# Reordering the second pair's routing in a two-pair mixture-of-experts kernel: step 4 before the table's turning, the plain part's transfer later, logits on both row halves

### What is the reference?

```python
x = x + _L0_conv_ref(_ln_c(x), ...)            # covariance gate
t = _to_tokens(x)
t = t + _L0_ffn_ref(_ln_t(t), ...)
# _L0_ffn_ref:
logits = jnp.einsum('bsd,de->bse', x, gate_w) + gate_b
probs = jax.nn.softmax(logits, axis=-1)
top_probs, top_idx = jax.lax.top_k(probs, 2)
top_probs = top_probs / jnp.sum(top_probs, axis=-1, keepdims=True)
dispatch = jnp.sum(jax.nn.one_hot(top_idx, n_experts) * top_probs[..., None], axis=-2)
h1 = jnp.einsum('bsd,edh->bseh', x, w1)
h2 = jnp.einsum('bsd,edh->bseh', x, w2)
hidden = jax.nn.silu(h1) * h2
expert_out = jnp.einsum('bseh,eho->bseo', hidden, w3)
out = jnp.einsum('bseo,bse->bso', expert_out, dispatch)
```

### What was edited?

- TensorE: the second pair's four logits products go alternately to the upper and lower half of the rows and into two banks (6 and 7), as the first pair's do, instead of all to the upper half and bank 7. VectorE reads them with two additions instead of one.
- All three plain steps use bank 6, where steps 0 and 1 had used bank 6 and step 2 bank 7; each waits until the one before was copied.
- TensorE's order after the second logits: step 3, plain projection 1, step 4, turning of the second table, plain projection 2, step 5. ScalarE's and GpSimd's lists follow: GpSimd scales step 4 before it weighs the second pair's routing.
- SyncE reads the second table's parts for steps 8, 9 and 10 with 11 first, then the first table's plain part (steps 0 to 2), then steps 12 to 15. The plain part had stood before steps 10 and 11.
- GpSimd scales steps 10 and 11 before the plain weighings, and step 12 and 13 between and after them.
- The last accumulator goes from its bank in four copies of 128 columns instead of two of 256, and each turning waits for its own piece.

```diff
-        def logits_psum(c, j):
-            at = (bank[6 + j % 2][:, j // 2 * E:(j // 2 + 1) * E], bank[7][:, j * E:(j + 1) * E])
-            return at[c]
+        def logits_psum(j):
+            return bank[6 + j % 2][:, j // 2 * E:(j // 2 + 1) * E]
...
-        def plain_psum(n):
-            return bank[6 + n // 2]
+        plain_psum = bank[6]
...
             read_table(0, range(EP - PLAIN))
-            read_table(1, (0, 1))
+            read_table(1, (0, 1, 2))
             read_table(0, (EP - PLAIN,))
-            read_table(1, (2, 3))
+            read_table(1, (3,))
...
@@ GpSimd
             scale(3)
+            scale(4)
             weights(1)
-            for n in range(4, EP):
+            for n in range(5, EP):
                 scale(n)
-            scale(8)
-            scale(9)
+            for n in range(EP, 12):
+                scale(n)
             weigh(0)
             weigh(1)
-            scale(10)
             add(1)
+            scale(12)
             weigh(2)
-            scale(11)
             add(2)
-            scale(12)
+            scale(13)
...
-            for n in range(13, STEPS):
+            for n in range(14, STEPS):
                 scale(n)
@@ ScalarE
             silu(2)
-            keep_plain(1)
             share(1)
             silu(3)
+            keep_plain(1)
+            silu(4)
             keep_dispatch(1)
             keep_plain(2)
-            silu(4)
             silu(5)
...
-            for own, kept in zip(columns, (acc_left, acc_right)):
-                nc.scalar.activation(acc[:, 1, own], acc_psum[1][:, own], ACT.Copy).then_inc(kept, 1)
+            for j in range(J):
+                own = slice(j * P, (j + 1) * P)
+                nc.scalar.activation(acc[:, 1, own], acc_psum[1][:, own], ACT.Copy).then_inc(acc_pieces, 1)
@@ TensorE
                 else:
+                    pe.wait_ge(y_kept, 1)
                     pe.wait_ge(dT_kept, 1)
                     pe.wait_ge(xst_kept, 1)
...
-                    part = halves[j % 2] if c == 0 else halves[0]
-                    last = nc.tensor.matmul(logits_psum(c, j), xst[part, c, j * P:(j + 1) * P], gw[part, :], start=True, stop=True)
+                    part = halves[j % 2]
+                    last = nc.tensor.matmul(logits_psum(j), xst[part, c, j * P:(j + 1) * P], gw[part, :], start=True, stop=True)
...
-                if n == 0:
-                    pe.wait_ge(logits_kept, 1)
-                elif n < PLAIN - 1:
+                if n < 2:
+                    pe.wait_ge(logits_kept, n + 1)
+                if n:
                     pe.wait_ge(y_kept, n)
-                else:
-                    pe.wait_ge(logits_kept, 2)
-                    pe.wait_ge(dT_kept, PAIRS)
...
             logits(1)
+            expand(3)
             project_plain(1)
-            expand(3)
+            expand(4)
             transpose_dispatch(1)
             project_plain(2)
-            expand(4)
             expand(5)
```

More of the change, by code:

```diff
@@ L193, in build @@
         y_made, y_kept, weighed, summed = sem("y_made"), sem("y_kept"), sem("weighed"), sem("summed")
-        projected, acc_kept, acc_left, acc_right, acc_T, last_left, last_right = sem("projected"), sem("acc_kept"), sem("acc_left"), sem("acc_right"), sem("acc_T"), sem("last_left"), sem("last_right")
+        projected, acc_kept, acc_pieces, acc_T, last_left, last_right = sem("projected"), sem("acc_kept"), sem("acc_pieces"), sem("acc_T"), sem("last_left"), sem("last_right")
         o_half, o_made, o_left, o_right = sem("o_half"), sem("o_made"), sem("o_left"), sem("o_right")
@@ L436, in keep_plain @@
                 act.wait_ge(y_made, n + 1)
-                nc.scalar.activation(y_buf[:, n, :], plain_psum(n)[:, :], ACT.Copy).then_inc(y_kept, 1)
+                nc.scalar.activation(y_buf[:, n, :], plain_psum[:, :], ACT.Copy).then_inc(y_kept, 1)
             def silu(n):
@@ L613, in search @@
                 dve.wait_ge(gb_in, 16)
[L614 to L617, removed]
-                else:
-                    last = nc.vector.tensor_tensor(lg[:, c], bank[7][:, 0:J * E].rearrange("p (j e) -> p j e", e=E),
-                                                   gb[:].unsqueeze(1).broadcast_to([P, J, E]), ALU.add)
+                for i in range(2):
+                    last = nc.vector.tensor_tensor(lg[:, c, i::2, :], bank[6 + i][:, 0:J // 2 * E].rearrange("p (j e) -> p j e", e=E),
+                                                   gb[:].unsqueeze(1).broadcast_to([P, J // 2, E]), ALU.add)
                 last.then_inc(logits_kept, 1)
@@ L823, in project_plain @@
                 pe.wait_ge(hidden_made, 2 * n + 2)
-                if n == 0:
-                    pe.wait_ge(logits_kept, 1)
-                elif n < PLAIN - 1:
+                if n < 2:
+                    pe.wait_ge(logits_kept, n + 1)
+                if n:
                     pe.wait_ge(y_kept, n)
-                else:
-                    pe.wait_ge(logits_kept, 2)
-                    pe.wait_ge(dT_kept, PAIRS)
                 for e in range(2):
-                    last = nc.tensor.matmul(plain_psum(n)[halves[e], :], w3[:, 2 * n + e, :], g_buf[:, n % G_BUFS, e, :], start=True, stop=True)
+                    last = nc.tensor.matmul(plain_psum[halves[e], :], w3[:, 2 * n + e, :], g_buf[:, n % G_BUFS, e, :], start=True, stop=True)
                 last.then_inc(y_made, 1)
@@ L839, in project @@
                 if n == PLAIN:
-                    pe.wait_ge(y_kept, PLAIN - 1)
+                    pe.wait_ge(y_kept, PLAIN)
                 if n == EP:
-                    pe.wait_ge(y_kept, PLAIN)
                     pe.wait_ge(dT_kept, PAIRS)
@@ L855, in untranspose_last @@
             def untranspose_last(i):
-                pe.wait_ge((acc_left, acc_right)[i], 1)
                 for j in range(J // 2):
                     at = i * TOK // 2 + j * P
+                    pe.wait_ge(acc_pieces, i * J // 2 + j + 1)
                     last = nc.tensor.matmul(ps_last[i][:, j * C:(j + 1) * C], acc[:, 1, at:at + P], eye[:], start=True, stop=True)
```

### Where does the old version spend its time?

The page is one execution under the profiler, slowest core; times in us unless marked ns, Lnnn a source line. Parts: engine busy times, 40 slices in busy tenths (PEclk is TensorE's granted clock), DMA queues, the critical chain, the costliest instruction groups (busy, mean ns, idle before and its releaser), DMA issues.

```text
span 82.1 us, 1289 instructions; the slowest of 8 cores (80.3 to 82.1 us)
## 1 busy us (share of the span) xinstructions
PE 69.3 (85%) x378; PEld 33.2 (40%) x378; DVE 45.1 (55%) x176; ACT 31.9 (39%) x80; POOL 32.8 (40%) x58
## 2 busy tenths in 40 slices
PE   0019999978499999999499999999988999999950
PEld 0004666867376333363134244243323244344240
DVE  4688644532986979359705708537254318357320
ACT  6006432334031335654527426246261237037030
POOL 6156000202140260042899263059999996000000
PEclk9999999999999999999999999999999999999999
DMA  0510399760000000169611597999900000010002
GB/s 25 102 27 14 92 213 179 144 154 12 0 0 0 0 0 16 73 143 243 185 24 64 192 32 160 271 239 229 217 12 0 0 0 8 0 57 7 0 0 64
DMA packets 8359, 6.56 MB, mean 80 GB/s; under 512 B 3488, under 2 KB 6304, under 8 KB 8352
## 3 DMA queue, kind: packets, MB, share of 16 engines
q1 hardware_dynamic: 8192, 6.41, 36.2%
q10 hardware_dynamic: 160, 0.07, 0.3%
HBM read 6.14 MB, written 0.33 MB: 79 GB/s over the span
## 4 chain that ended last, share of the span: by engine, by line
PE 72%; POOL 8%; DVE 6%; DMA 4%; issue 4%; ACT 3%; SPq 0%; DVEq 0%; ACTq 0%; POOLq 0%
PE bank L811 18%; PE bank L846 12%; PE bank L819 11%; PE bank L693 8%; PE bank L816 4%; DMA xs<-in_x 4%; PE bank L833 4%; POOL y_buf L346 3%; POOL xd L341 3%; PE bank L797 2%; PE bank L720 2%; PE bank L708 2%; POOL y_buf L352 1%; PE bank L699 1%; PE bank L860 1%
## 5 line engine op out<-in xcount | busy, mean ns | idle before, releaser
L652 DVE TENSOR_TENSOR g_buf<-s_buf,bank 128x512 f32<-128x512 f32 x32 | 22.0, 688 | 20.5 <-ACT s_buf L445 19.2
L811 PE MATMUL bank<-xst,w_in 64*128 64x512 f32 x64 | 32.5, 642 | 0.0
L445 ACT ACTIVATE s_buf<-bank 128x512 f32<-128x512 f32 x32 | 19.1, 598 | 22.4 <-PE bank L811 22.4
L819 PE MATMUL bank<-xd,w_in 64*128 64x512 f32 x52 | 23.6, 606 | 0.5 <-POOL xd L341 0.5
L341 POOL TENSOR_TENSOR xd<-xst,disp 128x512 f32<-128x512 f32 x13 | 16.3, 1274 | 8.1 <-DMA disp<-dispatch 8.1
L811 PEld LDWEIGHTS bank<-xst,w_in 64*128 64x128 f32 x64 | 11.9, 199 | 11.4 <-issue 11.3
L846 PE MATMUL bank<-g_buf,w 128*64 128x512 f32 x52 | 12.5, 604 | 0.0
L819 PEld LDWEIGHTS bank<-xd,w_in 64*128 64x128 f32 x52 | 8.7, 186 | 5.0 <-issue 3.3
L816 PE MATMUL bank<-xst,w_in 64*128 64x512 f32 x12 | 8.2, 808 | 0.0
L708 PE MATMUL bank<-ident,xn 128*128 128x128 f32 x4 | 1.8, 463 | 5.9 <-DVE xn L549 5.9
L846 PEld LDWEIGHTS bank<-g_buf,w 128*64 128x64 f32 x52 | 3.2, 136 | 8.6 <-DVE g_buf L652 5.0
(11 more groups left out here) (111 smaller groups left out, 80.8 us busy)
## 6 DMA issues: line engine op xcount, KB each, us to landing
disp<-dispatch SPq DMA_DIRECT2D x14, 128.0 KB, 3.8
w_in<-in_L_ffn_w SPq DMA_DIRECT2D x4, 256.0 KB, 7.7
disp<-dispatch SPq DMA_DIRECT2D x2, 512.0 KB, 11.6
disp<-dispatch SPq DMA_DIRECT2D x2, 384.0 KB, 7.8
w<-in_L_ffn_w SPq DMA_DIRECT2D x1, 512.0 KB, 7.1
disp<-dispatch SPq DMA_DIRECT2D x2, 256.0 KB, 8.9
xs<-in_x SPq DMA_DIRECT2D x2, 128.0 KB, 2.8
out<-o_buf SPq DMA_DIRECT2D x1, 128.0 KB, 1.7
```

What stands on the lines that cost most here:

```text
L445: nc.scalar.activation(s_buf[:, done % S_BUFS, :], ps_h1[done % TRIPLE][:, :], ACT.Silu).then_inc(silu_done, 1)
L652: nc.vector.tensor_tensor(g_buf[:, n % G_BUFS, e, :], s_buf[:, done % S_BUFS, :], ps_h2[done % TRIPLE][:, :], ALU.mult).then_inc(hidden_ma ...
L811: nc.tensor.matmul(ps_h1[done % TRIPLE][:, :], w_in[halves[1 - e], k, e, :], xst[halves[1 - e], q, :], start=True, stop=True).then_inc(h1_ ...
L819: nc.tensor.matmul(ps_h2[done % TRIPLE][:, :], w_in[own, k, e, :], xd[own, (scaled(n) - 1) % XD_BUFS, :], start=True, stop=True).then_inc( ...
```

### How fast was the old version?

| | before |
|---|---|
| median of 3 runs | 83.39 us (83.2 to 84.22) |
| profiled execution, its own time | 83.87 us |
| its span, slowest core (core 1) | 82.1 us |
| spans of the eight cores | 80.3 to 82.1 us |
| granted TensorE clock | 0.998 to 1.0 on all cores |
| busy: TensorE / VectorE / ScalarE / GpSimd | 69.3 / 45.1 / 31.9 / 32.8 us |
| expand products, mean of one (first / second factor, scaled) | 642 / 606 ns |
| GpSimd, one scaling of 128x512 | 1274 ns |
| moved in the five slices from 49.3 to 59.5 us | 160, 271, 239, 229, 217 GB/s |
| chain that ended last: TensorE / GpSimd / VectorE / DMA | 72 / 8 / 6 / 4% |

### Faster or slower?

The kernel now needs 1.5% more time.

| | before | after |
|---|---|---|
| median | 83.39 us (83.2 to 84.22) | 85.12 us (84.27 to 86.45) |
| ratio, 95% interval | | 1.0151 (1.0101 to 1.0201) |
| profiled execution, its own time / span of the slowest core | 83.87 / 82.1 us | 85.49 / 83.7 us |
| spans of the eight cores, mean | 80.3 to 82.1, 81.4 us | 81.0 to 83.7, 82.2 us |
| granted TensorE clock by core | 0.998 to 1.0 | 0.992 to 1.0 (1.0 on the slowest core) |

The kernel became 1.5% slower; 82.8 us had been predicted, with 81.6 to 84.0 as the range. Busy times hardly moved (TensorE 69.3 to 69.7 us, GpSimd 32.8 to 33.0), so the time went into waits. The interval of the ratio reaches just past 2%.

The account below looks back on a forecast made before the run. TensorE was taken to set the time from 45 us to the end. Gains of 2.1 us less a new 1.6 us stall, about 0.5 us net, plus 0.1 us from the last copies, gave 82.8 us, range 81.6 to 84.0.

Parts of the forecast that it names:

- Steps 10 and 11 lose their wait of 1.58 us: TensorE's pair of steps 10 and 11: scaling them before the plain part should remove the 1.58 us stall for GpSimd.
- The turning comes 1.8 us later, and the plain part lands 4.0 us later: Second table's turning behind step 4, at about 42.0 us; plain part, behind 0.52 MB more, near 58.2 instead of 54.21.
- Step 13's input follows 8.6 us after that landing, so a new wait of about 1.6 us: Seven GpSimd operations after the plain part: input at 66.8 us, wanted by TensorE near 65.2, a stall of about 1.6.
- The front ends 0.5 us earlier: TensorE's front: step 4 fills a gap, logits halve, step 3 loses about 1.0 us; step 5 ends about 0.5 earlier.
- The last copies, 0.1 us: End of the kernel: last copies in four pieces let the first turning start earlier, gaining 0.1 us.
- The other side: Unfavourable case: plain part landing at 60 us, step 13 starting at 68.7 instead of 67.3, kernel at 84.8 us.
- The sum: Whole kernel: gains of 2.1 us less the new 1.6 us stall, about 0.5 us net, plus 0.1 from the copies.

### Why was the prediction wrong?

**The main cause.** The new order in front (step 3 ahead of plain projection 1, and step 4, on TensorE and on GpSimd, ahead of the second table's turning and its routing weights) made the turning 1.96 us later on the mean of the cores (39.94 to 41.90) and with it every transfer of the second table, and gave TensorE nothing for it. With that front order put back alone, and the rest of the change kept, the first plain weighing began 1.47 us earlier than in the change (55.98 instead of 57.45) and the kernel took 82.97 us, 0.9913 of the time before; with the new order in place, 85.12 us, 1.0151. Which of the moves in front delays the turning by how much was not run. The delay reaches the end because GpSimd had no slack: seven operations of about 1.24 us, and a stand for the last transfer, lie between the plain part's landing and step 13's scaled input, and TensorE stood 2.29 us for it (mean), 2.94 us on the slowest core. With GpSimd scaling step 13 two operations earlier, and the turning as late as ever, that wait was 0.07 us and the kernel took 82.78 us, 0.9889 of the time before.

Point by point:

- *Steps 10 and 11 lose their wait of 1.58 us.* Right: the wait is zero on all cores. But 1.58 us was read on the slowest core alone; the mean over the cores was 1.16 us.
- *The turning comes 1.8 us later, and the plain part lands 4.0 us later.* Right: 1.96 us, and GpSimd's first weighing 3.90 us later, in the mean.
- *Step 13's input follows 8.6 us after that landing, so a new wait of about 1.6 us.* The mechanism was right, the size wrong. This is the step that failed: the 8.6 us count seven operations and no wait among them, but step 12, in the same list, needs the last transfer, 1 MB that now comes right behind the plain part. It landed 4.5 to 5.1 us after it, and the three operations ahead of step 12 fill only about 3.8 us. GpSimd stood 0.65 to 1.23 us for it on every core, 0.96 us in the mean; on the slowest core the input followed 10.1 us after the plain part (58.78 to 68.88), and the new wait was 2.94 us instead of 1.6. The late turning is not what makes this stand: with the early turning put back it was still 0.77 us in the mean. With that last transfer cut in two, so that step 12's rows land by themselves, the stand vanished, the mean wait was 1.43 us, and the ratio fell from 1.0151 to 1.0018. By the mean waits the rest of the miss lies in the two gains that were put too high, 1.16 us instead of 1.58 for steps 10 and 11 and 0.27 us instead of 0.5 in front. The Trainium skill's page DMA: Bandwidth & Descriptors, in the section on why a DMA increments its semaphore by 16, says that each of the up to 16 engines adds one when its own share has landed, so that only the full count means that all data have landed. GpSimd waits for the full count of the transfer for steps 12 to 15, and the traces agree: step 12 waited for the 1 MB of steps 12 to 15, and stopped waiting when 0.26 MB of its own came first.
- *The front ends 0.5 us earlier.* Too much: step 8 began 0.27 us earlier in the mean, 0.38 us later when the slowest cores of before and after are compared. Step 3, pulled ahead of plain projection 1, stood up to 1.09 us for its scaled input, which the prediction had at about 1.0 us. With the old front order, step 8 begins at 52.38 us against 52.43 in the change: the new order in front is worth nothing to TensorE. Each order has a wait there, 1.30 us ahead of plain projection 1 in the old order with the shared bank, up to 1.09 us ahead of step 3's scaled products in the new.
- *The last copies, 0.1 us.* Right, 1.60 to 1.49 us from the last projection's end to the last addition, on the slowest cores.
- *The other side: were the plain part to land at 60 us, the kernel would take 84.8 us.* It is what happened, except that the plain part came at 58.8 us on the slowest core and the missing time was the stand before step 12.
- The sum was made for one core of one execution. In the traced executions the change's cores spread over 2.7 us (81.0 to 83.7) and those of before over 1.8, so the mean span grew by only 0.74 us and the slowest by 1.6 us. That may be chance: in the other executions that its ratio compares the change's cores spread over 1.4 to 2.2 us, and those of the kernel before, in the executions measured later, over 1.2 to 2.8. The spread is not shown to be part of the cost.

### What carries over to other kernels?

A work item moved ahead of a small producer (here a turning that starts a table's way through device memory) delays all that hangs on it; price the whole chain to its last consumer, with each transfer that moves, not only the idle gap that the item fills. In an in-order list, a wait for data between the landing and the consumer adds to the sum, so look for one ahead of every item (here 0.96 us ahead of step 12), and put what the engine that sets the time needs next ahead of what only the end needs (here step 13 ahead of the third weighing, 1.0151 to 0.9889). The Trainium skill's page DMA: Bandwidth & Descriptors, in its rules for kernel authors, advises to issue a transfer early and wait late; the runs agree: the same kernel with the early turning, and so the early transfers, had a ratio of 0.9913 and with the late ones 1.0151, and moving GpSimd's wait for the plain part, with the transfer itself, behind steps 10 and 11 gained 0.9 to 1.2%.

### What did the runs show that was not expected?

Four logits products on alternate halves of the rows took 0.52 us instead of 0.96 us, but with both orders put back, and the faster logits kept, the kernel was at 1.0031 (0.9999 to 1.0064). The next projection stood 1.30 us there until the same bank had been read, where it had not waited before. That this is what eats the gain is likely but was not run: the bank was not given back alone, and in the traces step 8 still began 0.3 us earlier than before. Cutting the last 1 MB of transfers in two, the same bytes with step 12's rows for both halves first, was worth 1.3% by the ratios of two kernels that were each run beside the kernel before, with 1.0151 (1.0101 to 1.0201) and 1.0018 (0.9973 to 1.0063).
